# Row maxima of the second key chunk continue from the first chunk's, and a new interleaving of an attention phase

## The edit

The maximum of a diagonal unit of the second chunk starts from the value found for the same rows in the first chunk, given as the reduction's starting scalar, and not from LOWEST. So the entry of chunk 1 in `maxima` is that of the whole row; `join_maxima`, its tile `top` and its semaphore go, and GpSimd reads `maxima[:, :, TPC:, 1]`. This wants a clear unit taken ahead of the diagonal unit of its rows: the fills of tiles 4 to 7 are listed by hand, and the second unit in a fill waits until all fills before its own are taken. Both halves have the same fills in number and width as before. ORDER, FIRST_ORDER and LAST_TWO are new permutations of their letters, to suit the new places of the four pairs.

```diff
-    M_FILLS = [*fills(M_UNITS[:MU_HALF]), *fills(M_UNITS[MU_HALF:])]
+    M_FILLS = [*fills(M_UNITS[:MU_HALF]),
+               clear(4, 0), clear(4, 1, 3), clear(4, 2), clear(5, 0), clear(5, 2), clear(5, 1, 3), diagonal((5, 0), (5, 1)),
+               clear(6, 0), clear(6, 2), diagonal((5, 2), (5, 3)), clear(6, 1, 3), diagonal((6, 0), (4, 0)),
+               clear(7, 0), diagonal((6, 1), (4, 1)), clear(7, 2), clear(7, 1, 3), diagonal((6, 2), (4, 2)),
+               diagonal((7, 0)), diagonal((6, 3), (4, 3)), diagonal((7, 1)), diagonal((7, 2)), diagonal((7, 3))]
...
+    CHAIN_WAITS = {m: FILL_FIRST[FILL_AT[m]] for m in range(MU_HALF, MU) if m not in FILL_FIRST}
...
-    ORDER = ("mmsdsmsmvtmsdsmsmvmmsdssmvmsmsssm"
-             "msvsmsmsmvsdsmsmvsmsmsmsvsmsmssms"
-             "sssmsmvtmsmsmsvmsssmvs")
+    ORDER = ("dmsdsmvmssmssmvdsmmsmsvtsmmsmdssm"
+             "vmssmsmsvsmsmssmvsmsmsmsvsmssmsms"
+             "smsvtsmsmsmsvmssmsvmsm")
...
-    FIRST_ORDER = ("ssmdsmvmsssmmdsmvssmmsssmsmvtmsdm"
-                   "msdmsvmsmssmvsmsmsvmssmsmsvsssmms"
+    FIRST_ORDER = ("dssmsmvmdsssmmsmvssmdmsssmsmvtmsm"
+                   "dmsmsvmsmssmvsmsmsvmssmsmsvsssmms"
...
-    LAST_TWO = ("msdmsmsvsmssmvsdmstmssvsmsmmdssmv"
-                "mssmsmsvsmsdsmvsmssmsvsmssmmssssv"
+    LAST_TWO = ("dmsmsmdsvsmssmvsmstmdssvsmsmmssmv"
+                "mdssmsmsvsmssmvsmssmsvsmssmmssssv"
...
+        elif m in CHAIN_WAITS:
+            dve.wait_ge(m_taken, g * MU + CHAIN_WAITS[m])
...
             dve.tensor_tensor_reduce(out=scratch[bank][:, at], in0=m_ps[bank][:, at], in1=causal[:, N - n:], scale=1.0,
-                                     scalar=LOWEST, op0=ALU.add, op1=ALU.max, accum_out=top_of).then_inc(m_taken, 1)
+                                     scalar=maxima[:, h, t, 0:1] if kc else LOWEST, op0=ALU.add, op1=ALU.max, accum_out=top_of).then_inc(m_taken, 1)
...
-        def join_maxima(g):
-
-            dve.wait_ge(m_taken, (g + 1) * MU)
-            dve.wait_ge(shift_ready, QC * g)
-            dve.tensor_reduce(top[:], maxima[:, :, TPC:, :], mybir.AxisListType.X, ALU.max)\
-                .then_inc(top_ready, 1)
-
         def group(g):
             for m in range(MU):
                 if g and m == 0:
                     dve.wait_ge(shift_ready, QC * (g - 1) + 1)
+                if g and m == MU_HALF:
+                    dve.wait_ge(shift_ready, QC * g)
...
-                pool.wait_ge(top_ready, g + 1)
-                whole = top[:]
+                pool.wait_ge(m_taken, (g + 1) * MU)
+                whole = maxima[:, :, TPC:, 1]
```

More of the change, by code:

```diff
@@ L1353, in fills, with clear, diagonal @@
             yield kinds[max(left, key=lambda k: (i + 1) * shares[k] - shares[k] * count + len(kinds[k]))].pop(0)
-    M_FILLS = [*fills(M_UNITS[:MU_HALF]), *fills(M_UNITS[MU_HALF:])]
+    def clear(t, *heads):
+        return [(t, h, 0, N) for h in heads]
+    def diagonal(*units):
+        return [(t, h, 1, (t + 1) * P - N) for t, h in units]
+    M_FILLS = [*fills(M_UNITS[:MU_HALF]),
[3 more added lines that the diff above has]
+               diagonal((7, 0)), diagonal((6, 3), (4, 3)), diagonal((7, 1)), diagonal((7, 2)), diagonal((7, 3))]
+    assert sorted(unit for fill in M_FILLS for unit in fill) == sorted(M_UNITS)
     M_UNITS = [unit for fill in M_FILLS for unit in fill]
@@ L1362, in attention_programs @@
     assert len(M_UNITS) == MU and all(sum(map(width, fill)) == N for fill in M_FILLS)
+    CHAIN_WAITS = {m: FILL_FIRST[FILL_AT[m]] for m in range(MU_HALF, MU) if m not in FILL_FIRST}
+    assert all(M_UNITS.index((t, h, 0, N)) < CHAIN_WAITS[max(n for n in CHAIN_WAITS if n <= m)]
+               for m, (t, h, kc, _) in enumerate(M_UNITS) if kc)
     assert len(PAIR_AT) == PAIRS and all(M_UNITS[m + 1] in PAIRED for m in PAIR_AT)
@@ L1463, in attention_programs @@
     maxima = sb("maxima", [P, QPK, KB, QC], F32)
-    top = sb("top", [P, QPK, TPC], F32)
     shift = [sb(f"shift{i}", [P, SHIFT, QPK, TPC], BF16) for i in range(QC)]
@@ L1486, in attention_programs @@
     gain_ready = sem("gain_ready")
-    top_ready = sem("top_ready")
     high_ready = sem("high_ready")
@@ L1714, in group @@
                     output.invert(dve, INVERT[g], INVERT_AT.index(m))
-            join_maxima(g)
         for g in range(GROUPS):
```

## What the kernel has to compute

```python
def _L0_attn_ref(x, Wq, bq, Wk, bk, Wv, bv, Wo, bo):      # x: (2, 1024, 256), 32 heads of 8, 8 key/value heads
    ...
    scores = jnp.einsum('bhqd,bhkd->bhqk', q, k_rep) / scale
    scores = jnp.where((kpos > qpos)[None, None], -jnp.inf, scores)
    attn = jax.nn.softmax(scores, axis=-1)
    out = jnp.einsum('bhqk,bhkd->bhqd', attn, v_rep)
    ...
x = x + 0.5 * _L0_ffn_ref(_layernorm(x, axis=-1), ...)
x = x + _L0_attn_ref(_layernorm(x, axis=-1), ...)
x = x + 0.5 * _L0_ffn_ref(_layernorm(x, axis=-1), ...)
```

## Where the time went without the edit

| what | value |
|---|---|
| median of 3 runs | 759.84 us |
| profiled execution, its own time | 760.12 us |
| its span | 758.3 us, 15447 instructions |
| TensorE matmul (PE) busy | 728.4 us, 96% |
| VectorE (DVE) busy | 684.1 us, 90% |
| ScalarE (ACT) busy | 508.6 us, 67% |
| GpSimd (POOL) busy | 260.4 us, 34% |
| exponentials, L1739 | 626 tiles, 303.5 us, mean 573 ns |
| maxima with the causal mask, L1686 | 512, 220.3 us, mean 486 ns |
| maxima of clear chunks, L1689 | 128, 86.8 us, mean 688 ns |

### One profiled run, no edit

One profiled execution on the slowest core, in us unless ns is written; L12 is line 12 of the kernel. 1 busy time (PEld: TensorE's weight loads), 2 busy tenths in 40 slices (PEclk: granted clock), 3 DMA queues, 4 the chain that ended last, 5 costly groups with the idle time before them and its releaser, 6 DMA issues.

```text
span 758.3 us, 15447 instructions
## 1 busy us (share of the span) xinstructions
PE 728.4 (96%) x5290; PEld 513.2 (68%) x5290; DVE 684.1 (90%) x1989; ACT 508.6 (67%) x1022; POOL 260.4 (34%) x362
## 2 busy tenths in 40 slices
PE   6999999998999999999999999999999999999987
PEld 5887888787776555555555555555555687888876
DVE  5989999999699999999999999999984689989896
ACT  4644444414337899999999999999999734444441
POOL 2143435108842322333322233265245203433420
PEclk9999999999999999999999999999999999999999
DMA  9100000006873222433223334523322000000001
GB/s 322 59 1 0 1 1 1 1 2 207 265 227 73 61 53 57 97 82 77 48 56 67 90 80 120 116 49 83 86 67 52 13 5 0 1 29 1 29 1 55
DMA packets 28013, 49.87 MB, mean 66 GB/s; under 512 B 4896, under 2 KB 13248, under 8 KB 27424
## 3 DMA queue, kind: packets, MB, share of 16 engines
q1 hardware_dynamic: 27936, 48.90, 24.8%
HBM read 20.35 MB, written 14.88 MB: 46 GB/s over the span
## 4 chain that ended last, share of the span: by engine, by line
PE 69%; DVE 21%; ACT 3%; issue 3%; POOL 2%; PEld 1%; DMA 1%; PEldq 0%; DVEq 0%; POOLq 0%; ACTq 0%
PE att_o_ps L1612 18%; PE att_s_ps L1596 13%; PE att_m_ps L1555 10%; PE ffn_gate L218 8%; PE ffn_up L218 8%; PE ffn_y_ps L364 6%; DVE att_scratch L1686 3%; DVE ffn_hs L557 3%; DVE ffn_h L599 2%; DVE att_maxima L1689 2%; PE out_y_ps L1276 2%; DVE ffn_xn L181 2%; PE att_s_ps L1564 1%; DVE ffn_rank L543 1%; ACT q L1058 1%
## 5 line engine op out<-in xcount | busy, mean ns | idle before, releaser
L1739 ACT ACTIVATE att_probs<-att_s_ps 128x512 f32<-128x512 f32 x626 | 303.5, 573 | 16.0 <-PE att_s_ps L1596 12.4
L1686 DVE CUSTOM_DVE_ANT_0 att_scratch<-att_m_ps,att_causal 128x384 bf16<-128x384 f32 (+3 forms) x512 | 220.3, 486 | 7.5 <-PE att_m_ps L1555 5.9
L1596 PE MATMUL att_s_ps<-q,k 64*128 64x512 f32 (+2 forms) x750 | 203.6, 379 | 1.4 <-issue 0.4
L1555 PE MATMUL att_m_ps<-k,q 64*128 64x256 f32 (+3 forms) x768 | 201.3, 359 | 3.5 <-DVE att_maxima L1686 2.1
L1596 PEld LDWEIGHTS att_s_ps<-q,k 64*128 64x128 f32 x750 | 117.0, 184 | 69.6 <-ACT att_probs L1739 58.0
L1612 PE MATMUL att_o_ps<-att_probs,att_vs 128*32 128x512 f32 (+3 forms) x1536 | 156.4, 496 | 0.1
L1555 PEld LDWEIGHTS att_m_ps<-k,q 64*128 64x128 f32 x768 | 118.5, 184 | 48.2 <-DVE att_maxima L1686 23.3
L1791 POOL TENSOR_SCALAR_AFFINE_SELECT att_probs<-att_probs 128x512 f32<-128x512 f32 x128 | 80.2, 639 | 114.9 <-ACT att_probs L1739 114.3
L664 POOL TENSOR_TENSOR ffn_hs_lo<-ffn_hs,ffn_hs_hi 128x512 fp32r<-128x512 f32 x48 | 76.6, 1621 | 107.0 <-ACT ffn_hs_hi L459 107.0
L488 ACT ACTIVATE ffn_a<-ffn_h 128x512 f32<-128x512 f32 x64 | 40.5, 633 | 103.4 <-DVE ffn_h L599 103.2
L1689 DVE TENSOR_REDUCE att_maxima<-att_m_ps 128x1 f32<-128x512 f32 x128 | 86.8, 688 | 4.6 <-PE att_m_ps L1555 3.1
(11 more groups left out here) (141 smaller groups left out, 1341.1 us busy)
## 6 DMA issues: line engine op xcount, KB each, us to landing
q_rows<-qkv_parts SPq DMA_DIRECT2D x16, 512.0 KB, 4.3
q<-q_rows SPq DMA_DIRECT2D x32, 256.0 KB, 4.4
q<-q SPq DMA_DIRECT2D x16, 512.0 KB, 4.3
k<-k_rows SPq DMA_DIRECT2D x16, 160.0 KB, 5.2
k_rows<-qkv_parts SPq DMA_DIRECT2D x8, 256.0 KB, 3.2
k<-k SPq DMA_DIRECT2D x16, 128.0 KB, 4.4
out_num<-att_sums SPq DMA_DIRECT2D x128, 16.0 KB
x<-in_x SPq DMA_DIRECT2D x1, 1536.0 KB, 11.4
```

What stands on the lines that cost most here:

```text
L1555: pe.matmul(m_ps[unit_bank(n)][:, COLUMNS[m]], q[g % 2][m_lane, t // TPC, h, t % TPC * P:(t % TPC + 1) * P], k[g % 2][m_lane, keys], start ...
L1596: last = pe.matmul(s_all[S_BANK["s", n]][:, at:at + w], k[g % 2][lane, kb * P:(kb + 1) * P], q[g % 2][lane, qc, h, q0:q0 + w], start=True, ...
L1686: dve.tensor_tensor_reduce(out=scratch[bank][:, at], in0=m_ps[bank][:, at], in1=causal[:, N - n:], scale=1.0, scalar=LOWEST, op0=ALU.add, ...
L1739: act.activation(probs[u % len(probs)][:, h, SPAN[u]], s_all[S_BANK["s", n]][:, SPAN[u]], ACT.Exp, scale=SCALE).then_inc(exp_done, 1)
```

## Timing with the edit

The edit cost 0.79% of the run time.

The changed kernel takes 764.67 us (median of 6 runs, 763.94 to 766.38) beside 759.73 us of the kernel before in the same session. The medians are 4.9 us apart; the ratio estimated from all runs is 1.0079, about 6 us, with a 95% interval of 1.0064 to 1.0095. So it is 5 to 6 us slower, clear of the noise, and outside the predicted range on the side that was given 18%. The profiled execution of the changed kernel was the slowest of its six (766.38 us), that of the kernel before took 760.12 us.

What follows compares the result with a forecast made beforehand. Three engines nearly full together in the attention, the chain about 95% TensorE's; VectorE's 4.8 us could help only by closing ScalarE's gap. A third of at most 8.6 us, 2.8 us, off 759.84 gave 757.0 us, range 752.5 to 761.3 us.

Steps and rivals of the forecast that it cites:

- the side that was given 18%: Whole kernel: the chance 0.18 that the change makes it slower by over 0.3%.
- Reading the starting value from memory costs nothing: VectorE's maxima in the attention: a starting value read from memory instead of a constant was priced at nothing.
- The join: VectorE in the attention: removing it saves 0.30 us in each of 16 groups, 4.8 us, not one for one.
- 0.57 us gap: ScalarE's one wait for scores in a 22.77 us group; closing it gives at most 8.6 us over about 15 groups.
- The third that was to be had: Of the 8.6 us in ScalarE's gaps, 2.8 us expected from less waiting for banks and a more even sequence.
- The steady groups: Attention: one group of 22.77 us, between two equal pieces of the chain, from which the forecast read how full engines are.
- The waits that were added: Second unit of a fill: its wait asks for fills done while the first unit runs, priced at nothing.
- The way to the other side: ScalarE: four gains in a group's first 30 steps open a second 0.3 us gap in 15 groups, 764.3 us.

## Review

### Why the prediction was wrong

The main cause of the slowdown is the starting value. A maximum that begins from a value in memory takes about 60 ns longer than one that begins from a constant (747 against 687 ns at 512 columns, 346 against 284 at 128). There are 16 of them in each of the attention's 16 groups, 256 in all, which makes 15.3 us of VectorE. With the operand alone turned back into a constant the changed kernel took 759.69 us, 1.0009 of the kernel before, where the changed kernel itself stood at 1.0079. With the operand alone put into the old kernel it was slower by 0.47%, with twice as many operands by 1.64%.

- *Reading the starting value from memory costs nothing.* This is the step that failed. The prediction itself said that no row showed it; it then set the term to zero. It measured 15.3 us of VectorE and some 5 us of the time (1.0079 against 1.0009). The term hadn't the size of a detail: at 60 ns a piece, 256 pieces are three times the saving they were to pay for. The Trainium skill, "VectorE: DVE Perf Modes", section "Scalar operands", says that such an operand is either a constant in the instruction or a value read for each partition; the traces put the price of the second at 58 to 62 ns in this operation.
- *The join (the small reduction that put the two chunks' maxima together) takes 0.30 us of VectorE in each group, 4.8 us in all, and does not come off the end one for one.* Right, and even more so than forecast: with the join alone taken away the old kernel took 758.53 us, a ratio of 0.9993 with an interval across 1 (0.9978 to 1.0008).
- *ScalarE is nearly full, so only its 0.57 us gap a group is to be had, and a third of it will be.* ScalarE is nearly full, but nothing of the gap was had: it is 0.61 us in the changed kernel, and it stayed at 0.61 us with the operand taken out. The chain of waits had been TensorE's for about 95%, as the prediction itself read it, and TensorE was busy 219.4 of 222.0 us in nine and a half groups: ScalarE's gap is a wait for its scores, and no run made them come sooner. The third that was to be had, 2.8 us, rested on no row. From "VectorE's savings are worth little" the prediction went on to treat VectorE's costs as harmless. Those are different questions. TensorE, VectorE and ScalarE were nearly level (busy 98.8, 94.7 and 95.2% in those groups), so saving on one finds the next just behind, while adding to one soon makes it the slowest: 4.8 us less of VectorE gave nothing, 15.3 us more gave 3.6 us in the old sequence of steps, and as much again gave 8.9 us on top.
- *The steady groups were taken for the whole attention.* Ahead of them, from the start of the attention to the first copy of sums, lies a lead-in in which VectorE's maxima set the pace: in the kernel before they hold 60.0% of its chain of waits (38.8 + 13.3 + 7.9; chain from 207 to 244 us, by line):

```profile
by line: DVE att_scratch L1686 38.8%; DVE att_maxima L1689 13.3%; DVE att_scratch L1683 7.9%; PE att_o_ps L1612 6.9%; PE att_m_ps L1555 6.3%; PE att_s_ps L1596 5.2%; PE att_o_ps L1569 4.2%; PE qkv_swapped L218 3.8%; issue 3.8%; PE qkv_plain
```

Of the changed kernel's operands 20 fall into the lead-in, 20 x 60 ns = 1.2 us, and most of it comes through: the lead-in is 1.0 us longer than with the constant (38.9 against 37.9 us). In the old kernel with the operand alone it is 0.9 us longer for 22 of them. No term of the sum stood for it.

- *The waits that were added are free.* The runs agree: the changed kernel with the constant keeps all of them and is at 1.0009 (0.9994 to 1.0023).
- *The way to the other side: four gains close together open a second gap of 0.3 us in ScalarE, 764.3 us.* The time came out there, and a second gap is seen, 0.37 us. But more than half of it isn't the sequence's: with the constant, in the same sequence, the new gap was 0.17 us, the old one unchanged, and a group took as long as before (22.80 against 22.77 us). Nor does a gain stand near it: ScalarE ran 14 exponentials in a row for 7.2 us in front of the gap. The number came out by luck, by another mechanism. The new sequence with join and constant measured 1.0022 (1.0007 to 1.0037), 0.5 to 2.8 us, and its profile doesn't show where; that stays open.
- *Where the operand's time shows in the new sequence.* A steady group is 0.29 us longer than with the constant, and the chain of waits shows it at two places: 0.19 us where TensorE waits for VectorE to free a bank (0.38 us instead of 0.19), and 0.13 us at the end of the group, where two maxima with the operand lie on the chain itself. It is open why the operand cost more here (some 5 us) than in the old sequence (3.6 us). The wait for the bank falls into a long run of such units, from 414.15 to 418.45 us of the changed kernel, in which all eight of VectorE's maxima had the operand and none had a wait before it; that would fit, but no run told it apart.

### What to carry to other kernels

When a change gives an instruction a new operand, even a single value for each partition, price it before setting it to zero: find the same operation with and without it, and multiply by the count; here six operands of 60 ns cost more of VectorE than the join of 0.30 us that they replaced, and a group had 16. Where several engines are level, as here at 95 to 99% busy, a saving on one may be worth nothing while extra work on it costs time, and a second portion of it more than the first, so costs must be summed more carefully than gains. And look at the lead-in by itself: the engine that has slack in the steady state may set the pace there.

### What the runs showed of the hardware

- A row maximum over PSUM with a mask (a tensor-tensor-reduce) takes 687, 553, 420 and 284 ns at 512, 384, 256 and 128 columns with a constant starting value, and 747, 611, 479 and 346 ns with one read from SBUF. The surcharge was 58 to 62 ns at all four widths, and it doesn't depend on whether the value was written shortly before (747 and 611 ns in both cases).
- The join, a reduction of 32 values a row to 16, took 0.19 us itself and 0.30 us from the end of the step before it to the start of the next (412.46 to 412.76 us in the trace of the kernel before); without it the median moved by 0.1 us and the lead-in by 0.4.
- The mean granted clock was 0.91 in the stretch from 60 to 80 us in one profiled execution alone, that of the changed kernel, and 1.00 in the other seven; in that one the attention began 2.0 us later than in the trace of before. A comparison of two single traces has to be cut at a mark behind such a stretch, or it puts those 2 us down to the change.
